# A recommender tower on one core: gathers issued two and two behind a chunk's first tiles, and the next layer-1 products placed behind the second tile

### What is the reference?

```python
e = jnp.stack([tbl_f[ids[:, f]] for f in range(32)], axis=1)      # (512, 32, 32)
x0 = prev = e
outs = []
for W in (filter_0, filter_1):                                    # 128 maps each
    z = jnp.einsum('bhd,bmd->bhmd', x0, prev)
    b, h, m, d = z.shape
    cur = jax.nn.relu(jnp.einsum('bpd,pn->bnd', z.reshape(b, h * m, d), W[0]))
    prev = cur
    outs.append(cur)
z = jnp.sum(jnp.concatenate(outs, axis=1), axis=-1)
h = jnp.concatenate([z, dense_ctx], axis=1)
h = jnp.maximum(h @ W_top1 + b_top1, 0.0)
h = jnp.maximum(h @ W_top2 + b_top2, 0.0)
y = h @ W_top3
```

### Which lines change?

On GpSimd, two gathers go out behind the first tile's halving and two behind the second's (before: one, one, and two behind the third's). On VectorE, the first part of the layer-1 products moves from behind the first tile to behind the second, where the pair products already stood, and the small copy `place` moves from behind the third tile to behind the first.

```diff
@@ gpsimd, chunk(c, p) @@
                     if ahead:
-                        gather((p + LEAD) % 2, ((0,), (1,), (2, 3), ())[i])
+                        gather((p + LEAD) % 2, ((0, 1), (2, 3), (), ())[i])
                     if i > 0:
                         fold(c, i - 1, p)
@@ vector, chunk(c, p) @@
                 add_tile(c, 0, p)
+                place(c, p)
+                add_tile(c, 1, p)
                 if more2:
                     products(c + 2, p, 0)
-                add_tile(c, 1, p)
-                if more2:
                     products(c + 2, p, 2)
                 add_tile(c, 2, p)
                 if more1:
                     lower(c + 1, 1 - p)
                     pooling1(c + 1, 1 - p)
-                place(c, p)
                 if not (fixed and c == 0):
                     lower2(c - 1, 1 - p)
                 add_tile(c, 3, p)
```

### Where does the old version spend its time?

The page is one execution under the profiler, slowest core; times in us unless marked ns, Lnnn a source line. Parts: engine busy times, 40 slices in busy tenths (PEclk is TensorE's granted clock), DMA queues, the critical chain, the costliest instruction groups (busy, mean ns, idle before and its releaser), DMA issues.

```text
span 943.6 us, 17792 instructions
## 1 busy us (share of the span) xinstructions
PE 880.3 (93%) x3519; PEld 660.3 (70%) x3519; DVE 743.9 (79%) x2328; ACT 655.2 (69%) x2199; POOL 716.2 (76%) x834
## 2 busy tenths in 40 slices
PE   2989979999999999999999999999999999999998
PEld 1567757777777777767777777777777767767774
DVE  2498857897777788777779877777987777898893
ACT  2567747777766777776677777677777767777772
POOL 5167869877888887787888778788877878787780
PEclk9999999999999999999999999999999999999998
DMA  6756666557676656766765676675567667555430
GB/s 178 209 114 154 152 142 143 117 136 160 147 159 156 134 117 141 162 146 155 161 130 114 147 164 146 152 164 128 116 147 163 147 147 161 124 123 146 90 67 1
DMA packets 55480, 131.16 MB, mean 139 GB/s; under 512 B 8100, under 2 KB 19332, under 8 KB 55461
## 3 DMA queue, kind: packets, MB, share of 16 engines
q0 software_dynamic: 22240, 68.17, 40.7%
q1 hardware_dynamic: 31538, 59.99, 20.2%
q10 hardware_dynamic: 1683, 2.80, 0.9%
HBM read 60.67 MB, written 4.20 MB: 69 GB/s over the span
## 4 chain that ended last, share of the span: by engine, by line
PE 35%; POOL 20%; DMA 18%; issue 18%; DVE 3%; SPq 2%; ACT 2%; POOLq 1%; DVEq 0%; ACTq 0%
DMA x_shift<-x_rows 10%; POOL prod L293 9%; POOL emb L252 6%; PE t_dve L710 5%; PE t_act L710 5%; PE t_act L712 5%; PE t_act L711 5%; PE t_dve L712 5%; PE t_dve L711 5%; DMA x_rows<-emb 5%; DMA emb<-table_dram,row_ids 4%; POOL prod L275 4%; PE acc L683 3%; ACT prod L402 2%; DVE prod L542 1%
## 5 line engine op out<-in xcount | busy, mean ns | idle before, releaser
L402 ACT ACTIVATE prod<-t_act,weigh 128x128 f32<-128x128 f32 x2048 | 580.5, 371 | 195.8 <-PE t_act L712 194.0
L542 DVE SCALAR_TENSOR_TENSOR prod<-t_dve,weigh,prod 128x128 f32<-128x128 f32 x1792 | 473.5, 335 | 1.1 <-DVE prod L542 0.5
L293 POOL TENSOR_TENSOR prod<-prod 128x512 f32<-128x512 f32 (+1 forms) x255 | 333.2, 1307 | 10.4
L710 PE MATMUL t_dve<-w_hi,cur_hi 128*128 128x512 f32 x512 | 204.0, 399 | 39.9 <-DVE prod L542 39.9
L494 DVE TENSOR_TENSOR z<-x_shift,x_same 128x1024 f32<-128x1024 f32 x64 | 100.3, 1568 | 162.6 <-DMA x_shift<-x_rows 162.6
L710 PE MATMUL t_act<-w_hi,cur_hi 128*128 128x512 f32 x512 | 216.4, 423 | 0.1
L712 PE MATMUL t_act<-w_hi,cur_lo 128*128 128x512 f32 x512 | 201.1, 393 | 0.0
L711 PE MATMUL t_act<-w_lo,cur_hi 128*128 128x512 f32 x512 | 200.5, 392 | 0.0
L712 PE MATMUL t_dve<-w_hi,cur_lo 128*128 128x512 f32 x512 | 200.4, 391 | 0.0
L711 PE MATMUL t_dve<-w_lo,cur_hi 128*128 128x512 f32 x512 | 200.2, 391 | 0.0
L252 POOL DMA_INDIRECT emb<-table_dram,row_ids x128 | 133.6, 1044 | 39.7 <-issue 38.9
(11 more groups left out here) (77 smaller groups left out, 456.1 us busy)
## 6 DMA issues: line engine op xcount, KB each, us to landing
prod<-prod POOLq DMA_DIRECT2D x126, 512.0 KB, 4.7
x_shift<-x_rows SPq DMA_DIRECT2D x64, 512.0 KB, 6.2
x_pair<-x_rows SPq DMA_DIRECT2D x96, 128.0 KB, 5.3
x_same<-x_rows SPq DMA_DIRECT2D x32, 256.0 KB, 5.2
x_rows<-emb SPq DMA_DIRECT2D x64, 64.0 KB
w_raw<-w_dram ACTq DMA_DIRECT2D x8, 256.0 KB, 4.2
emb<-table_dram,row_ids POOLq DMA_INDIRECT x128, 3.7
w_raw<-wt_dram SPq DMA_DIRECT2D x2, 512.0 KB, 5.4
```

What stands on the lines that cost most here:

```text
L293: nc.gpsimd.tensor_tensor(src[:, dst, :], src[:, dst, :], src[:, other, :], ALU.add).then_inc(folded, 1)
L402: last = nc.scalar.activation(prod[i][:, HEADS * k + j, :], t_act[k % ARING][:, j * MAPS:(j + 1) * MAPS], ACT.Copy, scale=weigh[p][:, i, h ...
L542: nc.vector.scalar_tensor_tensor(dst, src, w, dst, ALU.mult, ALU.add).then_inc(added, 1)
L710: nc.tensor.matmul(bank[:, :], cur_hi[p][:, cols], w_hi[:, w], start=True, stop=False)
```

### How fast was the old version?

| | before |
|---|---|
| median of 3 runs | 938.97 us (935.41 to 939.64) |
| profiled execution, its own time | 945.5 us |
| span of that execution | 943.6 us |
| busy: TensorE / weight load | 880.3 (93%) / 660.3 us (70%) |
| busy: VectorE | 743.9 us (79%) |
| busy: ScalarE | 655.2 us (69%) |
| busy: GpSimd | 716.2 us (76%) |
| granted TensorE clock, mean | 0.993 of full speed |

### Faster or slower?

Faster: a run takes 4.6% less time than it did.

The kernel takes 894.75 us (median of four runs, 892.81 to 895.77) against 938.49 us before (median of four, 935.41 to 939.64): a ratio of 0.9536, 95% interval 0.9508 to 0.9565, or 43.7 us less. The profiled execution of before took 945.5 us, 7.0 us more than its median, so the pair shows more than the change is worth.

A forecast was written before the change was run, and what follows sets the result against it. Once the loop through VectorE, GpSimd and the transfers is cut, TensorE was to bound the kernel at about 25.9 us a chunk. Its 46.4 us of stalls less small waits, say 42 us, gave 897 us, range 889 to 913 us.

The forecast's parts named there:

- the loop: Product, second tile, second halving, last gather, transfers, next product: VectorE waits 4.99 us per chunk and TensorE stalls once.
- the change cuts the loop in two places: Second tile no longer behind the product; last gather right behind the second halving, at about 503.7 us instead of 509.07.
- some 10 us of slack replace the wait: Shifted rows land at about 516.6 us, their product starts near 526 us, replacing VectorE's wait of 4.99 us.
- TensorE is next to bind: Without waits TensorE needs about 25.9 us a chunk, against 22.6 us for VectorE and 24.5 us for GpSimd.
- the pause between tiles that both products make: VectorE's longest pause between tiles becomes both products, some 2.6 us, which four banks cover.
- the mean stall of 1.7 us: TensorE's waits for a free bank because VectorE is late: 46.4 us in 27 waits, 1.7 us each.
- The sum: Whole-kernel gain: 46.4 us of TensorE's bank waits less what small waits keep, say 42 us, giving 897 us.
- small waits: The part of TensorE's 46.4 us of bank waits expected to remain, leaving a gain of say 42 us.
- VectorE needs 22.6 us a chunk: VectorE's chunk without its wait for shifted rows: 27.54 - 4.99 = 22.6 us.
- The feared way to the other side: Earlier gathers and VectorE's denser work stretch GpSimd's chunk to 28.2 us, about 958 us; slower by over 0.5%: 0.04.

### Why was the prediction right?

The forecast was 897 us in a range of 889 to 913 us, and the kernel takes 894.75 us.

**The main cause.** Before, TensorE stalled once in each chunk because VectorE came late, and VectorE came late because its product waited 4.99 us for rows that its own previous product had delayed: product, second tile, GpSimd's halving, the last gather, the way through DRAM, next product, 27.54 us around. TensorE needs 26.16 us for a chunk, so the loop and not TensorE set the pace, by 1.38 us a chunk, or 44 us in 32 chunks. With the loop cut, VectorE's wait fell from 162.6 to 7.4 us in the whole execution, the weight loads' wait for VectorE's banks from 52.8 to 3.3 us, and the span by 51.0 us in the profiled pair (43.7 us in the medians); TensorE is now busy for 26.16 of 26.16 us in a chunk.

**That the loop, and not the products' place, is the cause** was shown by experiment: with the gathers alone moved earlier the kernel took 902.92 us, with the products alone moved 898.22 us, and with the products moved but the last gathers put one tile later than in the kernel before, 1,134.22 us (one run). The last of these has the products exactly where the change has them. A gain from products that no longer run beside GpSimd's additions is ruled out by the first: there they stood where they had stood.

**That the change cuts the loop in two places** was forecast, and left open what each is worth. Each place alone gives most of the gain (ratios 0.9592 for the gathers and 0.9553 for the products against 0.9536 for both, with overlapping intervals). In the steady stretch the moves don't add up: once the loop is shorter than TensorE's 26.16 us, shortening it further buys only slack. At the start the gathers alone fell behind: a wait of 10.43 us for the rows at 52.53 us, which the whole change doesn't have, and 273 matmuls of TensorE by 100 us against 305.

**That some 10 us of slack replace the wait** held. The last gather comes 3.69 us behind the second halving (3.1 us forecast). It starts at 468.70 us; with the 12.9 us that the kernel before needed from there, the rows are usable at 481.6 us, and the product starts at 491.01 us, 9.4 us later. With the writes of the rows to DRAM done once more, a delay of 4.9 to 5.1 us in that path, the kernel took 913.05 us: the delay was swallowed in the steady stretch and cost 18 us in all, at the start. With them done twice more, a delay of 9.2 to 10 us and a slower read-back, VectorE waited in about every other chunk and the kernel took 979.69 us.

**That TensorE is next to bind**, at 25.9 us a chunk, held with 26.16 us; from 100 to 840 us it waits for none of VectorE's banks, so the pause between tiles that both products make (1.9 and 2.4 us in two chunks, 2.6 forecast) is covered, as forecast. The forecast took the mean stall of 1.7 us off the chunk of 27.54 us (which gives 25.8, not 25.9) and so counted it in full; a stall of about 0.3 us behind ScalarE's bank is still there once a chunk.

**The sum** was 46.4 us of stalls, from 100 to 880 us, less small waits, 42 us. The medians differ by 43.7 us. That nearness is partly luck: the stalls were read from a profiled execution that took 945.5 us, 7 us over the median, with one stall of 5.8 us among them, and the whole of it had 52.8 us of the stall.

**That VectorE needs 22.6 us a chunk** did not hold: it is 24.08 us in a chunk after the change, and 23.6 us on average from 200 to 800 us. More of its work meets GpSimd's. The small subtraction of the second layer's rounded maps went from 702 to 1,474 ns on average, the copy of the selector from 307 to 594 ns, the pair product from 676 to 935 ns; the wide products got shorter, 1,568 to 1,240 ns. The slower ones come with the gathers' move, not with the products' place: the subtraction took 1,129 ns with the gathers alone moved and 707 ns with the products alone. That GpSimd's work beside it is what lengthens it is argued from where the two lie in time, not shown by a run. All of that stays under TensorE's 26.16 us, and so costs nothing here.

**The feared way to the other side**, a GpSimd that sets the pace with two gathers ahead of the fold, didn't occur: GpSimd is busy 21.18 us in a chunk and still waits for VectorE 44.5 us in the whole execution (88.9 us before).

### What carries over to other kernels?

When an engine waits once in each iteration for a transfer, follow the wait around: if the transfer's issue stands behind work that itself stands behind the waiting instruction, the loop sets the pace, and its length against the bottleneck's own work per iteration says what cutting it is worth. One cut that brings the loop under that work is enough, and a second one buys slack there and no time. Move the issue of prefetches as early as their buffers allow and the consumer as late as its own readers allow, and look at the start of the kernel apart from the steady stretch, since a slack that hides a delay later doesn't exist there yet: here the second cut, and each added delay, showed in the first 100 to 200 us.

### What was not expected of the hardware?

A GpSimd instruction can be held up for the whole length of a VectorE one. GpSimd's tiny addition of 128x4 takes 0.20 us by itself (at 458.46 us); issued at 480.02 us beside VectorE's product (479.87 to 481.08 us) it took 1.12 us and ended at 481.14 us, just behind it. The Trainium skill, SBUF — State Buffer, in its section "SBUF: two separate sides", says that a VectorE instruction with two inputs in SBUF and a GpSimd instruction that reads SBUF share a port pair that the first to start holds for its whole length, while the other blocks; this trace agrees, with 1.12 against 0.20 us.

A chain of small writes to DRAM can be dearer than one of them suggests. With the pair of writes of the rows to DRAM repeated twice in the order of the change, the first pair and its wait took 3.3 us; the two repeats took 5.1 and 4.9 us in one chunk (481.07 to 486.16 to 491.05 us), and 5.9 and 3.2 us in the one before (452.43 to 458.35 to 461.57 us).

With that pair of writes repeated twice in the order of before (1,282.82 us, one run), TensorE's granted clock was 0.53 from 20 to 40 us, where it ran 18 matmuls, and then 0.65 to the end, between its levels of 1.2 and 2.4 GHz, though it was busy nearly all the time; the same added writes in the order of the change took it to 0.91 over the first 200 us and to 0.969 over the whole execution. What made the difference stays open.
